# Projection stage of a cosine-attention block: q and k transposed two steps after their matmul, and the mean of the FFN weights taken in 64 pieces of one size from four staging slots

**Profile.** How to read it: one execution, slowest core, us unless ns; L and a number is a source line. 1 busy time by engine, 2 the same in 40 slices (tenths; PEclk the granted TensorE clock), 3 DMA queues, 4 the chain that set the end, 5 groups by cost and what they waited for, 6 DMA issues and landing times.

```text
span 4002.9 us, 65376 instructions; the slowest of 8 cores (3966.1 to 4002.9 us)
## 1 busy us (share of the span) xinstructions
PE 3793.8 (95%) x25653; PEld 1558.7 (39%) x25800; DVE 2110.4 (53%) x2541; ACT 1595.9 (40%) x1924; POOL 38.2 (1%) x76
## 2 busy tenths in 40 slices
PE   7969999999999999999999999999989999999999
PEld 3434444444333333333333333333334444444444
DVE  6634454443677777777777777777742201111010
ACT  3333222221555655555656656655610302112030
POOL 0000000000000000000000000000000000000000
PEclk9979999999999999999999999999999999999999
DMA  6554333232202002020110201002043101010000
GB/s 182 168 168 148 105 101 100 90 111 95 96 28 80 28 7 75 28 80 28 49 42 22 74 28 73 21 24 77 21 137 103 63 22 43 11 53 11 32 0 32
DMA packets 112954, 265.53 MB, mean 66 GB/s; under 512 B 6544, under 2 KB 72208, under 8 KB 106256
## 3 DMA queue, kind: packets, MB, share of 16 engines
q1 hardware_dynamic: 102288, 211.01, 15.8%
q0 software_dynamic: 10368, 50.34, 3.8%
HBM read 181.63 MB, written 79.69 MB: 65 GB/s over the span
## 4 chain that ended last, share of the span: by engine, by line
PE 74%; DVE 9%; issue 8%; DMA 4%; ACT 4%; SPq 1%; DVEq 0%; ACTq 0%; POOL 0%; POOLq 0%
PE ps_wa L500 8%; PE ps_wb L500 8%; PE ps_wa L536 7%; PE ps_av L550 6%; PE ps_wc L550 6%; PE ps_wc L627 6%; PE ps_wa L612 5%; PE ps_wb L612 5%; PE ps_wb L536 5%; DVE alo L793 4%; PE ps_x L560 3%; PE ps_wc L560 3%; ACT a L954 3%; PE ps_av L627 3%; PE ps_x L627 3%
## 5 line engine op out<-in xcount | busy, mean ns | idle before, releaser
L793 DVE SCALAR_TENSOR_TENSOR alo<-a 128x1024 bf16<-128x1024 f32 x1024 | 1210.1, 1215 | 434.1 <-ACT a L954 434.1
L954 ACT ACTIVATE a<-ps_wa,consts 128x1024 f32<-128x1024 f32 x512 | 570.5, 1114 | 724.0 <-PE ps_wa L536 724.0
L954 ACT ACTIVATE a<-ps_wb,consts 128x1024 f32<-128x1024 f32 x512 | 567.2, 1108 | 0.2 <-PE ps_wb L536 0.2
L973 ACT ACTIVATE hh_sb<-ps_wa,b1cs 128x512 bf16<-128x512 f32 x64 | 44.0, 687 | 634.9 <-PE ps_wa L612 634.9
L827 DVE SCALAR_TENSOR_TENSOR hl_sb<-h32b,hh_sb 128x512 bf16<-128x512 f32 x128 | 88.6, 692 | 358.1 <-ACT h32b L975 358.1
L550 PE MATMUL ps_wc<-a,vph 128*64 128x512 bf16 x1024 | 208.4, 403 | 50.0 <-DVE alo L793 50.0
L550 PE MATMUL ps_av<-a,vph 128*64 128x512 bf16 x1024 | 207.8, 401 | 39.9 <-DVE alo L793 39.9
L536 PE MATMUL ps_wa<-qph,kth 64*128 64x512 f16 x1024 | 200.9, 389 | 1.9 <-ACT a L954 1.4
L550 PE MATMUL ps_wc<-a,vpl 128*64 128x512 bf16 x1024 | 202.0, 389 | 0.0
L550 PE MATMUL ps_av<-a,vpl 128*64 128x512 bf16 x1024 | 201.1, 387 | 0.0
L536 PE MATMUL ps_wb<-qph,kth 64*128 64x512 f16 x1024 | 195.3, 377 | 4.2
(11 more groups left out here) (158 smaller groups left out, 6153.2 us busy)
## 6 DMA issues: line engine op xcount, KB each, us to landing
xnat<-x_all POOLq DMA_DIRECT2D x32, 512.0 KB, 4.5
wt<-W1T POOLq DMA_DIRECT2D x8, 2048.0 KB, 10.3
wt<-W2T POOLq DMA_DIRECT2D x32, 512.0 KB, 4.8
wt<-W1T SPq DMA_DIRECT2D x8, 2048.0 KB, 14.8
wt<-W2T SPq DMA_DIRECT2D x32, 512.0 KB, 3.5
wst<-w_qkv SPq DMA_DIRECT2D x12, 1024.0 KB, 6.4
kscr_hi<-stg_h SPq DMA_DIRECT2D x16, 512.0 KB, 3.0
kscr_lo<-stg_l SPq DMA_DIRECT2D x16, 512.0 KB, 4.3
```

What stands on the lines that cost most here:

```text
L793: e.scalar_tensor_tensor(out=alo[T % 4][:], in0=a32[T % 4][:], scalar=1.0 / HALF_UP, in1=a32[T % 4][:].bitcast(BF16)[:, 1:2048:2], op0=ALU ...
L954: e.activation(out=a32[T % 4][:], in_=ps_s[T % 2][:], func=AF.Exp, scale=1.0 / (QKS * QKS), bias=exp_bias).then_inc(s_exp, 1)
L973: e.activation(out=hh_sb[:, ft * CH:(ft + 1) * CH], in_=hslots[ft % 4], func=AF.Relu, bias=b1c[:, ft:ft + 1])
```

**Timings so far.**

| what | value |
|---|---|
| median of 3 runs (lowest, highest) | 4014.46 us (3992.9, 4081.64) |
| profiled execution, time | 4004.76 us |
| profiled execution, span of its slowest core (6) | 4002.9 us |
| spans of the 8 cores | 3966.1 to 4002.9 us |
| busy, core 6: TensorE, VectorE, ScalarE, GpSimd | 95%, 53%, 40%, 1% |
| chain of waits, by engine | TensorE 74%, VectorE 9%, issue 8%, DMA 4%, ScalarE 4% |

**Computes.**

```python
xn = layernorm(x)
q, k, v = split(xn @ w_qkv); q, k = q / norm(q), k / norm(k)      # per head of 64
attn = softmax(q @ k.T * exp(min(logit_scale, log 100))) @ v
gamma_i = mean(abs(W_i))                                          # one number for each of W1, W2
Wq_i = clip(round(W_i / (gamma_i + 1e-5)), -1, 1)
y = x + (attn @ w_out + b_out) + (relu(xn @ Wq1.T + b1) @ Wq2.T + b2)
```

**Change tried.** The transposes of a q or k step, and the work of ScalarE and VectorE on them, come two steps later instead of one; for that the normalised tile has three buffers instead of two. The staging tile `wt` is divided into four slots of 4 KB a partition. The weights come as 64 pieces of 128x1024 (32 of W1, 32 of W2), each with a pass of its own on ScalarE, every second step from step 32 to step 157 (before: 40 passes from step 26 to step 139). GpSimd issues a piece's load six steps ahead in its program instead of at the step itself, and waits only for the pass that read the same slot four pieces earlier.

```diff
--- before.py
+++ after.py
@@ -114,7 +114,7 @@
     rcol2 = SB("rcol2", [128, 2], F32)
     grow = SB("grow", [1, 1], F32)
     g2row = SB("g2row", [1, 1], F32)
-    gacc = SB("gacc", [128, 42], F32)
+    gacc = SB("gacc", [128, 66], F32)
     wt = nc.alloc_sbuf_tensor_at("wt", [128, FF], F32, offset=RQB)
     wqt = nc.alloc_sbuf_tensor_at("wqt", [128, FF], F8, offset=RQB + 16384)
 
@@ -131,7 +131,7 @@
     stg_off = ra.off
     stg_h = [ra.take(f"stg_h{i}", [128, 4 * CH], BF16) for i in range(3)]
     stg_l = [ra.take(f"stg_l{i}", [128, 4 * CH], BF16) for i in range(3)]
-    qk32 = [ra.take(f"qk32_{i}", [128, 512], F32) for i in range(2)]
+    qk32 = [ra.take(f"qk32_{i}", [128, 512], F32) for i in range(3)]
     qkr = [ra.take(f"qkr{i}", [128, 512], F32) for i in range(2)]
     sqb = ra.take("sqb", [128, 512], F32)
     xth = [ra.take(f"xth{i}", [128, 8 * CH], BF16) for i in range(2)]
@@ -186,7 +186,7 @@
     d_x = [sem(f"d_x{i}") for i in range(2)]
     d_ws = [sem(f"d_ws{i}") for i in range(2)]
     d_stg = [sem(f"d_stg{i}") for i in range(3)]
-    d_wost, d_xnst, d_gam = sem("d_wost"), sem("d_xnst"), sem("d_gam")
+    d_wost, d_xnst, d_gam = sem("d_wost"), sem("d_xnst"), [sem(f"d_gam{i}") for i in range(4)]
     d_kqv = [sem(f"d_kqv{i}") for i in range(2)]
     d_q2ld, d_q2st = sem("d_q2ld"), sem("d_q2st")
     d_cx = [sem(f"d_cx{i}") for i in range(2)]
@@ -253,9 +253,7 @@
     NWP = 16
     WP_AT = {s: 2 + s // 2 for s in range(0, 4 * 7, 2)}
 
-    GAM_AT = {}
-    for i in range(40):
-        GAM_AT.setdefault(step0[1] + 2 + (i * (NS - step0[1] - 20)) // 40, []).append(i)
+    GAM_AT = {step0[1] + 8 + 2 * n - n // 32: n for n in range(64)}
 
     def wpiece(j):
 
@@ -406,7 +404,7 @@
                 src, w, dst = ffn_src(i)
                 if cols.start == 0:
                     if i == 0:
-                        e.wait_ge(s_gam, 40)
+                        e.wait_ge(s_gam, 64)
                     else:
                         e.wait_ge(v_q2, n)
                         e.wait_ge(d_q2st, 16 * i)
@@ -477,7 +475,7 @@
             if n >= 2:
                 e.wait_ge(v_kl, n - 1)
             for i in range(4):
-                mm = e.transpose(tr_ps[n % 2][:, i * 128:(i + 1) * 128], qk32[n % 2][:, i * 128:(i + 1) * 128], ident)
+                mm = e.transpose(tr_ps[n % 2][:, i * 128:(i + 1) * 128], qk32[n % 3][:, i * 128:(i + 1) * 128], ident)
             mm.then_inc(t_tr, 1)
 
         e.wait_ge(d_const, 48)
@@ -499,13 +497,13 @@
                 for j, (xx, ww) in enumerate(((xh, wh), (xl, wh), (xh, wl))):
                     mm = e.matmul(mm_ps[s % 4], xx, ww, start=(dc == 0 and j == 0), stop=(dc == 7 and j == 2))
             mm.then_inc(t_mm, 1)
-            if s >= 1 and STEPS[s - 1][1] < 4:
-                qk_transposes(s - 1)
+            if s >= 2 and STEPS[s - 2][1] < 4:
+                qk_transposes(s - 2)
             if s in XT_AT:
                 x_transposes(XT_AT[s])
 
 
-        for i, col in ((0, 40), (1, 41)):
+        for i, col in ((0, 64), (1, 65)):
             e.wait_ge(v_gsum, 2)
             if i == 1:
                 e.wait_ge(v_gr, 3)
@@ -689,9 +687,9 @@
             else:
                 e.tensor_scalar_mul(out=rnrm[n % 2][:], in0=rnrm[n % 2][:], scalar1=QKS).then_inc(v_rn, 1)
             e.wait_ge(v_rn, 3 * n + 3)
-            if n >= 2:
-                e.wait_ge(t_tr, n - 1)
-            e.tensor_mul(out=qk32[n % 2][:].rearrange("p (h j) -> p h j", h=8),
+            if n >= 3:
+                e.wait_ge(t_tr, n - 2)
+            e.tensor_mul(out=qk32[n % 3][:].rearrange("p (h j) -> p h j", h=8),
                          in0=qkr[n % 2][:].rearrange("p (h j) -> p h j", h=8),
                          in1=rnrm[n % 2][:].unsqueeze(2).to_broadcast([128, 8, 64])).then_inc(v_nm, 1)
 
@@ -727,8 +725,8 @@
         for s, (c, cg, t) in enumerate(STEPS):
             if cg < 4:
                 qk_squares(s)
-            if s >= 1 and STEPS[s - 1][1] < 4:
-                qk_low(s - 1)
+            if s >= 2 and STEPS[s - 2][1] < 4:
+                qk_low(s - 2)
             if cg < 4:
                 qk_normalise(s)
             else:
@@ -742,9 +740,9 @@
             if s in WP_AT:
                 w_low(WP_AT[s])
 
-        e.wait_ge(s_gam, 40)
-        e.tensor_reduce(out=gacc[:, 40:41], in_=gacc[:, 0:8], axis=AX.X, op=ALU.add).then_inc(v_gsum, 1)
-        e.tensor_reduce(out=gacc[:, 41:42], in_=gacc[:, 8:40], axis=AX.X, op=ALU.add).then_inc(v_gsum, 1)
+        e.wait_ge(s_gam, 64)
+        e.tensor_reduce(out=gacc[:, 64:65], in_=gacc[:, 0:32], axis=AX.X, op=ALU.add).then_inc(v_gsum, 1)
+        e.tensor_reduce(out=gacc[:, 65:66], in_=gacc[:, 32:64], axis=AX.X, op=ALU.add).then_inc(v_gsum, 1)
         for i, rc in ((0, rcol1), (1, rcol2)):
             e.wait_ge(t_gam, 2 * i + 1)
             e.tensor_scalar(out=grow[:], in0=ps_x[0:1, 0:1], scalar1=1.0 / (FF * D), scalar2=EPS_Q,
@@ -912,8 +910,8 @@
         for s, (c, cg, t) in enumerate(STEPS):
             if cg < 4:
                 qk_copy(s)
-            if s >= 1 and STEPS[s - 1][1] < 4:
-                qk_high(s - 1)
+            if s >= 2 and STEPS[s - 2][1] < 4:
+                qk_high(s - 2)
             if cg < 4:
                 qk_norm(s)
             else:
@@ -926,10 +924,11 @@
                 x_std(LN_AT[s])
             if s in WP_AT:
                 w_high(WP_AT[s])
-            for i in GAM_AT.get(s, ()):
-                w = FF if i < 8 else D
-                e.wait_ge(d_gam, 16 * (i + 1))
-                e.activation(out=wt[:, 0:w], in_=wt[:, 0:w], func=AF.Abs, accum_out=gacc[:, i:i + 1]).then_inc(s_gam, 1)
+            if s in GAM_AT:
+                n = GAM_AT[s]
+                cols = slice((n % 4) * 1024, (n % 4 + 1) * 1024)
+                e.wait_ge(d_gam[n % 4], 16 * (n // 4 + 1))
+                e.activation(out=wt[:, cols], in_=wt[:, cols], func=AF.Abs, accum_out=gacc[:, n:n + 1]).then_inc(s_gam, 1)
 
         def evacuate(u):
             e.wait_ge(t_av, 32 * (u + 1))
@@ -982,21 +981,21 @@
                 e.wait_ge(t_xt, 2 * (tile - 1))
             e.dma_start(out=xnat[tile % 2][:], in_=x_all[tile * 128:(tile + 1) * 128, :]).then_inc(d_x[tile % 2], 16)
 
-        def load_gam(i):
-            src, w, _ = ffn_src(i)
-            if i >= 1:
-                e.wait_ge(s_gam, i)
+        def load_gam(n):
+            i, cols = quant_piece(n)
+            if n >= 4:
+                e.wait_ge(s_gam, n - 3)
             else:
                 e.wait_ge(v_wlo, NWP)
-            e.dma_start(out=wt[:, 0:w], in_=src).then_inc(d_gam, 16)
+            e.dma_start(out=wt[:, (n % 4) * 1024:(n % 4 + 1) * 1024], in_=ffn_src(i)[0][:, cols]).then_inc(d_gam[n % 4], 16)
 
         for tile in range(4):
             load_x(tile)
         for s in range(NS):
             if s in XT_AT and XT_AT[s] + 2 < N // 128 and XT_AT[s] >= 2:
                 load_x(XT_AT[s] + 2)
-            for i in GAM_AT.get(s, ()):
-                load_gam(i)
+            if s + 6 in GAM_AT:
+                load_gam(GAM_AT[s + 6])
 
     with nc.Block() as block:
         @block.sync
```

**Effect.** The edit saved 1.6% of the run time.

| | before | changed |
|---|---|---|
| median of all executions (lowest, highest) | 4161.55 us (3992.9, 4365.67) | 3960.11 us (3932.4, 4210.63) |
| ratio, 95% interval | 1 | 0.9843 [0.9808, 0.9877] |
| profiled execution, time | 4004.76 us | 3932.40 us |
| span of core 6, the slowest in both | 4002.9 us | 3930.6 us |
| first matmul of the attention on core 6 | 1020.0 us | 947.1 us |

The ratio is a gain of 1.57% [1.23, 1.92], or 62.9 us [49.3, 76.9] of 4004.76 us: clear of noise, and under 2%.

The account below looks back on a forecast made before the run. The prediction took TensorE to bound the projections: 61 us of missing matmuls won, about 5 us more won later and given back, so 4004.76 - 60 is about 3945 us, range 3920 to 3985 us.

Parts of the forecast that it names:

- 61 us of missing matmuls on core 6: Projections: TensorE ran 718 and 911 instructions where 960 run undisturbed; the missing 291, at 0.21 us, are 61 us, clock included.
- The change acts on both ends: Projections, q/k tile: early load, a pass a quarter as long and a second step remove nearly all 58.1 us of waits.
- the room of about 1 us: Projections: copy to normalised tile takes 4.2 us against a step of 5.18 us, so one step leaves about 1 us.
- The load is issued six steps ahead: FFN weight loads during the projections: issued some 30 us ahead, so that they no longer hold ScalarE; no separate size given.
- The 5 us given back: Later projections: small waits add about 5 us of gain, given back for 24 more passes and piece loads beside other loads.
- The rival: Projections: pieces land late behind x loads in GpSimd's order; 64 waits of 2 us cost 128 us, about 4070 us; slower: 0.03.

**Why the time came out close to the forecast, and which steps did not hold.**

Two steps of the forecast failed: the size of its one large term, 61 us of missing matmuls on core 6, where 73 us were won; and the early issue of the loads as a cause, with the price that it set on late ones, since late loads cost the changed kernel nothing. The mechanism as a whole was right.

**The cause of the gain.** It is what the forecast named: TensorE no longer waits for the normalised q and k tile. On core 6 that wait fell from 58.1 us to 0, and the first attention matmul came at 947.1 instead of 1020.0 us; nothing behind it changed (2982.9 and 2983.5 us). The waits came from ScalarE, which works in program order and stood for 97.2 us until loads of the FFN weights had landed: in the kernel before with only these loads issued earlier (and the passes six steps later), it stood for 4.4 us, TensorE's wait fell to 14.3 us, and the kernel took 0.9889 [0.9862, 0.9916] of the time before. That ScalarE does not go round a wait is seen in rows of before (start us, us, what, idle before it):

```profile
199.71 0.38 PE L500 MATMUL ps_wb<-wql,xth 128*128 128x512 bf16 x1
219.21 3.62 ACT L932 ACTIVATE wt<-wt 128x4096 f32<-128x4096 f32 x1 [16.26 <-DMA wt<-W1T]
222.82 0.58 ACT L882 ACTIVATE qkr<-ps_wb 128x512 f32<-128x512 f32 x1
```

The last matmul of a tile began at 199.71 us, and ScalarE copied this tile only at 222.82 us, right behind the pass over the weights. The Trainium skill says the same, in "PSUM — Partial Sum Buffer", section "Engine vs sequencer instructions": the queues of ScalarE, VectorE and GpSimd are strictly first in, first out. For ScalarE these rows agree. ScalarE's hold is 16.26 us there; the 13.23 us that the forecast took for it are the load itself, which GpSimd issued 3 us after ScalarE had begun to wait.

**"The change acts on both ends", as a sum.** The forecast took the early loads, the short passes and the second step together and did not say what each is worth alone. They overlap. Of the 61.5 us by which the median core reaches the attention earlier, the new handling of the weights alone gives 48 us and the second step alone 38 us, 86 us together (against the same four cores of before, 57 of 70 us and 36 of 59 us); either cures most of the other's waits. They leave different rests. In the changed kernel put back to one step, 12 waits of up to 3.4 us remain; the two longest, half of their 12.5 us, come from the work of VectorE and ScalarE on a layernorm and a weight piece. In the second of these two the copy comes 2.4 us behind the tile's last matmul, and VectorE starts 2.4 us instead of 0.7 us behind the copy; of these 4.1 us TensorE waits 3.0 us, which bears out the room of about 1 us that the forecast gave to one step. In the kernel before with two steps but its old loads and passes, 20.9 us remain on core 0, of them 16.7 us in one wait: a hold of 18.2 us, its pass of 3.6 us and 4.5 us up to the tile's transposes, less the 9.6 us for which TensorE still had work.

**"The load is issued six steps ahead", as a cause.** This step failed. With the loads issued late again in the changed kernel, ScalarE stood for 98.1 us, as before the change, and the time stayed at 0.9829 [0.9804, 0.9855] of before, as good as the change's 0.9843. There the work is done by the second step together with the small pieces, with which no hold is longer than 8.7 us; behind the longest of them the tile was there 0.1 us before TensorE came to it. The early issue showed a gain only with one step of distance.

**The size, 61 us on core 6.** This step failed too. The attention began 73 us earlier there: the term was too small by 12 us. The forecast counted instructions of TensorE from 200 to 600 us against the 960 of a later window that it took for undisturbed. In the changed kernel those windows hold 985 and 972, so by that pace 328 were missing and not 291, which at 200/978 = 0.204 us is 67 us; and the window from 600 to 800 us, which the forecast put at about 5 us and gave back, ran 951 against 983, another 6.5 us. A window with other steps in it is not the full pace of this one: the 960 hold 112 short transposes, the 985 hold 156 in the same time.

**The 5 us given back** for 24 more passes and for loads beside other loads did not come. ScalarE was busy 296.2 us before and 299.2 us after in that stretch, and a load of 512 KB took a median of 5.7 to 6.3 us to land where it had been 4.8 us, but TensorE waited for neither.

**From one core to the kernel.** The two errors made the forecast of the gain (60 us, to 3945 us) too small for core 6. That it met the measured ratio, 62.9 us [49.3, 76.9], is in part luck: core 6 gained the most. The 8 cores reached the attention between 53.8 us (core 1) and 72.9 us (core 6) earlier, and the median core by 61.5 us. The chances, 0.8 for within 2%, fit 1.57%; but the gain is no null result, its interval excludes 1 by more than 1%.

**The rival.** The forecast's way to a slower kernel was pieces that land late, at 2 us for each of 64. They did not land late, and where they were made to, 98.1 us of holds moved the attention's start by half a microsecond. The rival priced a hold of ScalarE as if it were a wait of TensorE; between them lies the time for which TensorE still has work.

**What to carry to other kernels.**

A wait on an engine off the critical path costs only what exceeds the time for which the engine that needs its work still has other work. To compare with that time, take the longest hold and add what must follow it before the result is there, here the pass and 4.3 to 4.5 us more; the sum of the holds says nothing (98.1 us in holds of up to 8.7 us cost nothing, one hold of 18.2 us cost 16.7). So there are two cures, issuing the load ahead of the instruction that precedes it in the queue, or a further step of software pipelining at the price of one more buffer; before taking both, ask what the second still finds to do. Here the early issue on top of the second step and the small pieces bought no time (0.9829 without it, 0.9843 with it). And the pace of an undisturbed window is a yardstick only for a window with the same mix of work.

**What the runs showed of the hardware.**

The waits cost more than their length. In the kernel before TensorE waited 21.65 us and then ran at the lower of its two clock levels, 1.2 GHz (granted clock 0.50 from 227.36 to 232.40 us, 1.00 from 232.50 to 240.00 us). The rows (start us, us, what):

```profile
205.33 0.38 PE L500 MATMUL ps_wa<-wql,xth 128*128 128x512 bf16 x1
227.36 1.09 PE L480 MATMUL ps_wc<-consts,qk 128*128 128x128 f32 x4 [21.65 <-DVE qk L694]
...
230.80 0.63 PE L500 MATMUL ps_wa<-wql,xth 128*128 128x512 bf16 x1
231.23 0.63 PE L500 MATMUL ps_wa<-wqh,xth 128*128 128x512 bf16 x1
...
232.47 0.38 PE L500 MATMUL ps_wa<-wqh,xth 128*128 128x512 bf16 x1
232.69 0.38 PE L500 MATMUL ps_wa<-wqh,xtl 128*128 128x512 bf16 x1
```

From start to start a matmul of 512 columns took 0.43 us at first and 0.22 us from 232.47 us on, at 2.4 GHz. Over the projections of core 6 TensorE was busy 19.5 us longer for the same work, at a mean granted clock of 0.97 instead of 0.99: more than a quarter of the 73 us were clock and not waiting. The Trainium skill, in "TensorE: Matmul & The Clock Gate", section "Wait — 56ns, not 53.3ns?", has 426.7 ns cold and 215.7 ns warm from start to start for 512 columns; the trace agrees.
